# Sliding-window scores over 96 keys for each block of 32 tokens, and the last output product in two column halves

### Which function is being tuned?

```
xn = layernorm(x)                                  # x: 2 x 1024 x 256
q, k, v = xn Wq^T, xn Wk^T, xn Wv^T                # 16 query heads, 4 key heads, 128 wide
q, k = rope(rms_norm(q)), rope(rms_norm(k))
scores = q k^T / sqrt(128), kept where 0 <= t - s <= 64, else -inf
s = softmax(scores) v Wo^T                         # 2 x 1024 x 256
# a small net on the last token only
thought = layernorm(xn)[:, -1] agg_w + agg_b
4 times: thought += gelu(layernorm(thought) d1_w + d1_b) d2_w + d2_b
y = layernorm(xn + sigmoid(xn gate_w + gate_b) * (thought bc_w + bc_b))
out = x + s * silu(y)
```

### What does the change do?

A tile's tokens are taken in four blocks of 32, each with a window of 96 keys. The four score products of a step then have 96 moving columns instead of 128, and the mask addition, maximum, exp and division cover 384 columns instead of 512. The probabilities are still laid out as four groups of 128 columns, with the 32 unused columns of each group set to zero once at the start, so that X and C keep their sizes (Va and Vb change their roles by halves). The mask is loaded as four small DMAs and put together on GpSimd by five copies. For step 7 the output product goes by two halves of 128 columns into two banks of their own (R:1, R:0); tile 2's gate product and the addition of x run over the sum of the other three steps (so:2, then fin:2 on GpSimd), and each half is then multiplied (rs), added (rf) and stored by its own DMA, one issued by SP and one by ACT. The orders of all engines, the banks and the slots are changed too: among others the copies xTe:0, kTe:0, pTe:0 and pTe:1 go from DVE to ACT, and gst:1 comes ahead of gy:2.

```diff
 PE_ORDER = units("""
-    warm:0 warm:1 warm:2 xT:1 warm:3 rep:0 Ka:1 xT:2 warm:4 Ka:2 K:1 K:2 mean:0 Q:0 var:0 Q:4 V:2 Q:5 aggm:0 kT:2
-    Q:1 mean:1 xT:0 V:1 var:1 T:4 K:0 d1:0 Q:7 Q:3 d2:0 T:1 G:1 d2T:0 Q:2 mean:2 kT:0 G:2 var:2 T:7 T:3 Q:6 kT:1 T:5
-    d1:1 S:3 S:4 d2:1 T:2 S:5 d2T:1 S:2 mean:3 T:6 S:1 var:3 T:0 S:6 X:3 S:0 d1:2 X:4 C:3 X:2 C:4 X:5 S:7 d2:2 O:4
-    d2T:2 C:5 mean:4 X:6 C:2 var:4 X:0 O:5 C:0 d1:3 X:7 X:1 O:0 C:7 d2:3 C:1 d2T:3 O:2 bc:0 O:1 C:6 O:3 O:6 O:7
+    warm:0 warm:1 warm:2 xT:1 warm:3 rep:0 Ka:1 xT:2 warm:4 Ka:2 K:1 K:2 mean:0 Q:0 var:0 Q:4 V:2 Q:5 kT:2
+    aggm:0 Q:1 mean:1 xT:0 V:1 var:1 T:4 K:0 d1:0 Q:7 Q:3 d2:0 T:1 G:1 d2T:0 Q:2 mean:2 G:2 kT:0 var:2 T:7 T:3
+    Q:6 kT:1 T:5 d1:1 S:4 S:3 d2:1 T:2 S:5 d2T:1 S:2 T:6 mean:3 S:1 T:0 var:3 S:6 X:3 S:0 d1:2 X:4 C:3 X:2 C:4
+    S:7 X:5 d2:2 O:4 d2T:2 C:5 mean:4 X:6 C:2 var:4 X:0 O:5 C:0 X:1 d1:3 X:7 O:0 C:7 d2:3 C:1 d2T:3 O:2 bc:0 C:6
+    O:1 O:3 O:6 R:1 R:0
 """)
 
 ACT_ORDER = units("""
-    xTe:1 xTe:2 ksq:1 ksq:2 qsq:0 qsq:4 ve:2 qsq:5 kTe:2 qsq:1 ve:1 qTe:4 ve:0 ksq:0 gelu:0 qsq:7 qsq:3 trow:0
-    rows:0 qTe:1 gate:1 qsq:2 gate:2 qTe:3 qsq:6 qTe:5 gelu:1 trow:1 exp:3 exp:4 qTe:0 exp:2 exp:5 pTe:4 gelu:2
-    exp:6 trow:2 exp:0 exp:1 pTe:6 exp:7 cTe:0 pTe:7 gelu:3 cTe:7 trow:3 cTe:1 cTe:6 silu:1 silu:2
+    xTe:1 xTe:2 ksq:1 ksq:2 qsq:0 qsq:4 ve:2 kTe:2 qsq:5 qsq:1 xTe:0 ve:1 ksq:0 ve:0 gelu:0 qsq:7 qsq:3 trow:0
+    qTe:1 rows:0 qsq:2 kTe:0 qTe:4 gate:1 qTe:3 gate:2 qsq:6 qTe:5 gelu:1 trow:1 exp:3 exp:4 qTe:0 exp:2 exp:5
+    pTe:4 gelu:2 exp:6 trow:2 exp:0 exp:1 pTe:6 pTe:0 exp:7 cTe:0 pTe:1 pTe:7 gelu:3 trow:3 cTe:7 cTe:1 cTe:6
+    silu:1 silu:2
 """)
 
 DVE_ORDER = units("""
-    stats:1 xn:1 stats:2 xn:2 wplus:0 cen:0 tab:0 tab:1 krot:2 fve:0 kcos:2 qrot:0 ft:0 kadd:2 qcos:0 aggv:0 qadd:0
-    qrot:4 stats:0 agg:0 qcos:4 krot:1 xn:0 qadd:4 qrot:5 xTe:0 cen:1 qcos:5 fve:1 qadd:5 kcos:1 ft:1 tab:2 kadd:1
-    qrot:1 zz:0 qcos:1 krot:0 qadd:1 kcos:0 kadd:0 qrot:7 qcos:7 qadd:7 qrot:3 th:0 qcos:3 gbias:1 qadd:3 cen:2
-    kTe:0 gbias:2 fve:2 qTe:7 qrot:2 qcos:2 ft:2 qadd:2 kTe:1 qrot:6 zz:1 qcos:6 msk:3 qadd:6 mx:3 msk:4 qTe:2 mx:4
-    th:1 msk:5 cen:3 rinv:3 qTe:6 msk:2 fve:3 mx:2 rinv:4 mx:5 ft:3 pTe:3 msk:0 rinv:2 msk:6 zz:2 rinv:5 mx:6 cTe:3
-    mx:0 pTe:2 cTe:4 pTe:5 msk:7 msk:1 mx:7 rinv:6 mx:1 th:2 rinv:0 norm:0 cen:4 rinv:1 cTe:5 cTe:2 fve:4 pTe:0
-    rinv:7 ft:4 zz:3 pTe:1 th:3 bcv:0 hb:0 gu:1 gu:2 gy:1 gy:2 gst:1 gst:2 gz:1 gz:2 gg:1 so:1 gg:2 so:2 fin:2
+    stats:1 xn:1 stats:2 xn:2 wplus:0 tab:0 cen:0 tab:1 krot:2 fve:0 kcos:2 qrot:0 qcos:0 kadd:2 ft:0 aggv:0
+    qadd:0 qrot:4 stats:0 agg:0 qcos:4 krot:1 xn:0 qadd:4 qrot:5 cen:1 qcos:5 qadd:5 fve:1 tab:2 kcos:1 ft:1
+    qrot:1 kadd:1 zz:0 qcos:1 krot:0 qadd:1 kcos:0 kadd:0 qrot:7 qcos:7 qadd:7 qrot:3 th:0 qcos:3 qadd:3 gbias:1
+    cen:2 gbias:2 fve:2 qrot:2 ft:2 qTe:7 qcos:2 qadd:2 kTe:1 qrot:6 zz:1 qcos:6 qadd:6 msk:3 msk:4 mx:3 qTe:2
+    mx:4 th:1 msk:5 mx:5 cen:3 rinv:3 qTe:6 msk:2 rinv:4 mx:2 fve:3 ft:3 pTe:3 msk:0 rinv:2 msk:6 mx:0 rinv:5
+    mx:6 zz:2 cTe:3 cTe:4 pTe:2 pTe:5 rinv:6 msk:1 mx:1 th:2 msk:7 rinv:0 norm:0 cen:4 cTe:5 cTe:2 fve:4 mx:7
+    rinv:1 rinv:7 ft:4 zz:3 th:3 bcv:0 hb:0 gu:1 gu:2 gy:1 gst:1 gy:2 gst:2 gz:1 gz:2 gg:1 so:1 gg:2 so:2 rs:1
+    rs:0 rf:1 rf:0
 """)
 
 POOL_ORDER = units("""
-    lrs:1 lrs:2 kr:1 kr:2 root:0 rq:0 kmul:2 rq:4 qmul:0 lrs:0 rq:5 qmul:4 rq:1 root:1 qmul:5 kmul:1 kr:0 qmul:1
-    rq:7 kmul:0 qmul:7 rq:3 qmul:3 rq:2 root:2 qmul:2 rq:6 qmul:6 norm:3 root:3 norm:4 norm:2 norm:5 norm:6 norm:1
-    root:4 norm:7 grs:1 grs:2 fin:1
+    lrs:1 lrs:2 kr:1 kr:2 root:0 rq:0 kmul:2 rq:4 qmul:0 lrs:0 rq:5 qmul:4 root:1 qmul:5 rq:1 kr:0 kmul:1 qmul:1
+    rq:7 kmul:0 qmul:7 rq:3 qmul:3 root:2 masks:0 rq:2 qmul:2 rq:6 qmul:6 norm:3 root:3 norm:4 norm:2 norm:5
+    norm:6 norm:1 root:4 norm:7 grs:1 grs:2 fin:1 fin:2
 """)
 
 SP_ORDER = units("""
-    vcopy:2 vcopy:1 store:1 store:2
+    vcopy:2 vcopy:1 store:1 half:0
 """)
 
...
-K_SLOTS = [[2, 1], [0]]
-T_SLOTS = [[0], [4, 1, 3, 2], [5, 6], [7]]
-PROB_SLOTS = [[3, 5, 0], [4, 1], [2, 6, 7]]
-PT_SLOTS = [[3, 2, 0, 7], [4, 5, 6], [1]]
-CT_SLOTS = [[3], [4, 5, 0, 7], [2], [1, 6]]
+K_SLOTS = [[1], [2, 0]]
+T_SLOTS = [[0], [1, 3], [5, 6], [4, 7, 2]]
+PROB_SLOTS = [[3, 5, 0, 7], [4, 1], [2, 6]]
+PT_SLOTS = [[3, 7], [5, 6], [4, 2, 0, 1]]
+CT_SLOTS = [[3], [4, 5, 0, 1], [7], [2, 6]]
...
-        maskt = sb("maskt", [128, TILES, 2, 128], BF16)
+        mask_in = sb("mask_in", [128, 2, 2, 128], BF16)
+        maskt = sb("maskt", [128, 1 + 4, KEYS], BF16)
...
-        gsl = gg = so = res = silu_s
+        gsl = gg = res = silu_s
+        so = [silu_s[:, 0], gate_s[:, 1]]
...
+        def windows_of(s):
+
+            held = prob[:, slot(PROB_SLOTS, s)]
+            return bass.AP(tensor=held.tensor, offset=held.offset, ap=[held.ap[0], [256, 2], [128 + BLOCK, 2], [1, KEYS]])
+
...
-                return (qT[:, i].rearrange("p (u h t) -> p h u t", u=2, h=G),
-                        bank_of("T", i)[:, :].rearrange("p (h u t) -> p h u t", u=2, h=G))
+                return (qT[:, i].rearrange("p (u h t) -> p h u t", u=BLOCKS, h=G),
+                        bank_of("T", i)[:, :].rearrange("p (h u t) -> p h u t", u=BLOCKS, h=G))
...
-            sp.dma_start(maskt[:, :, :, :], masks).then_inc(l_mask, 16)
+            for h in range(G):
+                sp.dma_start(mask_in[BLOCK * h:BLOCK * h + BLOCK, :, :, :],
+                             masks[0:64, 0].rearrange("(a t) u k -> t a u k", a=2)).then_inc(l_mask, 16)
...
-                    sp.dma_start(Vb[0:64, i - 1], Va[0:64, i - 1]).then_inc(l_vlow[i - 1], 16)
+                    sp.dma_start(Vb[64:128, i - 1], Va[0:64, i - 1]).then_inc(l_vlow[i - 1], 16)
                     if i < TILES:
-                        sp.dma_start(Vb[64:128, i], Va[64:128, i - 1]).then_inc(l_vup, 16)
+                        sp.dma_start(Vb[0:64, i], Va[64:128, i - 1]).then_inc(l_vup, 16)
                 if kind == "store":
                     after_wide(sp, "fin", i)
-                    sp.dma_start(out[i - 1], res[:, i - 1]).then_inc(st_out[i - 1], 16)
-            for n in (1, 2):
-                sp.wait_ge(st_out[n - 1], 16)
+                    sp.dma_start(out[i - 1], res[:, i - 1]).then_inc(st_out[0], 16)
+                if kind == "half":
+                    after_dve(sp, "rf", i)
+                    sp.dma_start(out[1][:, half_of(i)], res[:, 1, half_of(i)]).then_inc(st_out[1], 16)
+            for k in range(3):
+                sp.wait_ge(st_out[k], 16)
 
...
-                keys = kTb[:, j, 128 * (n - 1):128 * (n - 1) + 192].rearrange("p (a c) -> p a c", c=64)
-                windows = [keys[:, 0:2][:, ::-1, :], keys[:, 1:3]]
-                for u in range(2):
-                    for b in range(2):
-                        c = 2 * u + b
-                        last = nc.tensor.matmul(bank[:, 128 * c:128 * c + 128].rearrange("p (a c) -> p a c", a=2),
-                                                qT[:, s, 128 * c:128 * c + 128], windows[u], start=True, stop=True)
+                for u in range(BLOCKS):
+                    first = 128 * (n - 1) + BLOCK * u
+                    last = nc.tensor.matmul(bank[:, KEYS * u:KEYS * u + KEYS], qT[:, s, 128 * u:128 * u + 128],
+                                            kTb[:, j, first:first + KEYS], start=True, stop=True)
                 last.then_inc(pe["S"], 1)
...
-                turned = bank_of("C", s)[:, :].rearrange("p (h u t) -> p u h t", h=G, u=2)
-                probs = pT[:, slot(PT_SLOTS, s)].rearrange("p (u h t) -> p u h t", h=G, u=2)
-                for u in range(2):
-                    last = nc.tensor.matmul(turned[:, u], (Vb, Va)[u][:, n - 1, DH * j:DH * j + DH], probs[:, u], start=True,
-                                            stop=True)
+                turned = bank_of("C", s)[:, :].rearrange("p (h u t) -> p u h t", h=G, u=BLOCKS)
+                probs = pT[:, slot(PT_SLOTS, s)].rearrange("p (u h t) -> p u h t", h=G, u=BLOCKS)
+                for a in range(2):
+                    last = nc.tensor.matmul(turned[:, 2 * a:2 * a + 2], (Vb, Va)[a][:, n - 1, DH * j:DH * j + DH],
+                                            probs[:, 2 * a:2 * a + 2], start=True, stop=True)
                 last.then_inc(pe["C"], 1)
...
+            def project_half(k):
+                j = LAST % KV
+                after_copy(eng, "cTe", LAST)
+                eng.wait_ge(l_wo[j], 16)
+                bank_free(eng, "R", k)
+                for h in range(G):
+                    last = nc.tensor.matmul(bank_of("R", k)[:, 0:128], cT[:, slot(CT_SLOTS, LAST), 128 * h:128 * h + 128],
+                                            Wo[:, G * j + h, half_of(k)], start=(h == 0), stop=(h == G - 1))
+                last.then_inc(pe["R"], 1)
 
...
-                for c in range(4):
-                    last = nc.scalar.activation(prob[:, b, 128 * c:128 * c + 128],
```

(102 more changed lines are left out.)

### What does the profiler show before the change?

The page is one execution under the profiler, slowest core; times in us unless marked ns, Lnnn a source line. Parts: engine busy times, 40 slices in busy tenths (PEclk is TensorE's granted clock), DMA queues, the critical chain, the costliest instruction groups (busy, mean ns, idle before and its releaser), DMA issues.

```text
span 86.8 us, 1641 instructions; the slowest of 8 cores (85.1 to 86.8 us)
## 1 busy us (share of the span) xinstructions
PE 81.0 (93%) x488; PEld 56.1 (65%) x488; DVE 64.0 (74%) x161; ACT 47.1 (54%) x189; POOL 41.2 (47%) x72
## 2 busy tenths in 40 slices
PE   5897899999999999999999999999999999999950
PEld 5772445446453427575678996887996776888830
DVE  1405029999999999999999999999891500577960
ACT  2310177537555998244618999899981565102300
POOL 4142219999994879792634283800475000004230
PEclk9999999999999999999999999999999999999999
DMA  0589999998999999400000000000000000000003
GB/s 25 60 248 388 250 283 312 310 351 319 355 339 256 285 358 309 110 0 0 0 8 0 0 0 0 0 8 4 0 0 0 0 0 0 8 4 0 0 17 104
DMA packets 4059, 10.21 MB, mean 118 GB/s; under 512 B 593, under 2 KB 1682, under 8 KB 3794
## 3 DMA queue, kind: packets, MB, share of 16 engines
q1 hardware_dynamic: 4048, 10.11, 38.4%
q10 hardware_dynamic: 2, 0.00, 0.0%
HBM read 9.45 MB, written 0.26 MB: 112 GB/s over the span
## 4 chain that ended last, share of the span: by engine, by line
PE 73%; DVE 13%; DMA 6%; issue 3%; SPq 1%; ACT 0%; DVEq 0%
PE bank L533 16%; PE bank L397 12%; PE bank L497 8%; PE bank L522 8%; DMA xt<-x 6%; PE bank L505 5%; PE bank L481 5%; PE net L573 5%; PE net L590 5%; PE bank L418 3%; PE bank L407 2%; DVE bank L896 2%; DVE t L887 1%; DVE t L903 1%; DVE sq L929 1%
## 5 line engine op out<-in xcount | busy, mean ns | idle before, releaser
L397 PE MATMUL bank<-Wq,xT 128*128 128x512 f32 x32 | 15.2, 603 | 0.0
L656 ACT ACTIVATE junk<-bank 128x128 bf16<-128x128 f32 (+1 forms) x44 | 11.5, 277 | 6.7 <-PE bank L397 4.5
L533 PE MATMUL bank<-Wo,cT 128*128 128x256 f32 x64 | 14.9, 381 | 0.0
L533 PEld LDWEIGHTS bank<-Wo,cT 128*128 128x128 f32 x64 | 11.8, 190 | 1.9 <-issue 0.4
L781 POOL TENSOR_TENSOR prob<-prob,rinv 128x512 f32<-128x512 f32 x7 | 7.3, 1047 | 10.7 <-DVE rinv L1035 10.4
L676 ACT ACTIVATE prob<-bank,nb 128x128 f32<-128x128 f32 x32 | 11.3, 383 | 0.1
L770 POOL TENSOR_TENSOR t<-t,rq 128x512 f32<-128x512 f32 x8 | 8.3, 1039 | 4.8 <-DVE t L903 4.6
L656 ACT ACTIVATION_READ_ACCUMULATOR junk<-bank 128x1 f32 (+1 forms) x44 | 9.2, 208 | 0.0
L397 PEld LDWEIGHTS bank<-Wq,xT 128*128 128x128 f32 x32 | 5.6, 190 | 5.4 <-issue 5.4
L737 POOL TENSOR_TENSOR rq<-sse,neghalf 128x4 f32<-128x4 f32 x8 | 8.3, 1039 | 0.6
L497 PE MATMUL bank<-kTb,qT 128*128 128x128 f32 x64 | 8.4, 277 | 0.0
(11 more groups left out here) (123 smaller groups left out, 166.9 us busy)
## 6 DMA issues: line engine op xcount, KB each, us to landing
Wq<-wq SPq DMA_DIRECT2D x4, 512.0 KB, 10.6
Wo<-wo SPq DMA_DIRECT2D x4, 512.0 KB, 18.3
d_s<-d1w SPq DMA_DIRECT2D x1, 1024.0 KB, 10.9
d_s<-d2w SPq DMA_DIRECT2D x1, 1024.0 KB, 13.2
Wk<-wk SPq DMA_DIRECT2D x2, 256.0 KB, 5.7
Wv<-wv SPq DMA_DIRECT2D x1, 512.0 KB, 6.9
rows_s<-rows SPq DMA_DIRECT2D x1, 512.0 KB, 17.3
Vb<-Va SPq DMA_DIRECT2D x3, 128.0 KB, 11.5
```

Of the source, the lines that this page charges most:

```text
L397: last = nc.tensor.matmul(dst, xT[:, n, c, :], w[:, c, :], start=(c == 0), stop=(c == DC - 1))
L533: last = nc.tensor.matmul(projected(n), cT[:, slot(CT_SLOTS, s), 128 * h:128 * h + 128], Wo[:, G * j + h, :], start=(s == first_of(n) and ...
L656: last = nc.scalar.activation(junk[rows_, at % 2, 128 * h:128 * h + 128], bank_of(of, i)[rows_, 128 * h:128 * h + 128], ACT.Square, accum_ ...
```

### How fast was the old version?

| | |
|---|---|
| time, median of 3 runs | 89.14 us (88.35 to 89.32) |
| the profiled execution's own time | 88.56 us |
| its span on the slowest core | 86.8 us (cores 85.1 to 86.8) |
| mean granted clock | 0.996 to 1.000 |
| PE, PEld busy | 81.0, 56.1 us |
| DVE, ACT, POOL busy | 64.0, 47.1, 41.2 us |
| chain that ended last | PE 73%, DVE 13%, DMA 6%, issue 3% |

### What was expected?

TensorE was taken to bound the kernel from 22 us on, with VectorE nearly as full and shrinking too. Sum: 89.14 - 1.8 (score products) + 0.1 (end) = 87.4 us, 8 in 10 between 86.2 and 89.0.

### What happened to the run time?

Run time went up by 1.6%.

| | before | after |
|---|---|---|
| time, median of 5 runs | 88.71 us | 90.43 us |
| ratio to before, 95% interval | | 1.016 (1.0102 to 1.0218) |
| the profiled execution's own time | 88.56 us | 90.19 us |
| its span on the slowest core (all cores) | 86.8 us (85.1 to 86.8) | 88.5 us (86.2 to 88.5) |
| PE, DVE, ACT, POOL busy | 81.0, 64.0, 47.1, 41.2 us | 81.8, 63.3, 47.9, 41.8 us |

The kernel became 1.6% slower, where 87.4 us and 2% less had been forecast. The ratio leaves out two of the five runs of after (101.71 us, with one die at granted clocks of 0.83 to 0.86, and 91.71 us) as slow ones, and of one set of experiments, on a chip that held most cores at 0.85, before too (101.28 us there), only the cores near clock 1.00 are read.

What follows compares the result with a forecast made beforehand.

Steps and rivals of the forecast that it cites:

- The forecast gain of 1.8 us: TensorE, score products: eight steps save 8 x 0.225 = 1.8 us, all on the chain.
- the weight load does not hold them there: Score products on TensorE: at 96 moving columns the four take three quarters, 0.67 us instead of 0.90, not held by weight load.
- the small net's product with two moving columns: Evidence on weight load: its two records took 0.12 us, less than 0.17 us of a 96-column product.
- A term put at nothing: the new orders: Engine lists: four copies go from VectorE to ScalarE, which has 6.8 and 3.5 us free; no cost for reordering.
- The rival in the prediction: Small net and gate: chain does not shorten, TensorE waits at mean, var, d1; end 0.6 us longer; 89.7 us; slower 0.08.
- VectorE shrinks by 3 to 4 us: VectorE over the span: a quarter fewer mask and maximum columns, four copies moved to ScalarE; 3 to 4 us less.
- the mask copies on GpSimd are harmless: GpSimd: mask copies, about 1 us estimated, fall where it has 4 us free.
- The end: After bc: so:2 waits for gg:2, GpSimd adds x, two rf follow; gst:1 returns about 0.4 us; 0.1 us worse.
- the rival's 0.6: Rival's claim for the end: the POOL addition and the two rf lengthen it by 0.6 us; slower 0.08.

### Why was the prediction wrong?

**The main cause.** The change was forecast to be 2% faster and came out 1.6% slower (1.0102 to 1.0218). The forecast gain of 1.8 us was never there, and the new orders of the engines ahead of the scores put TensorE about 0.9 us behind. Both are shown. With the blocks of 96 keys alone, in the orders of before, the stretch from the first product of the small net to bc took 63.12 us against 63.20, and the kernel 1.0057 of before (0.9977 to 1.0138). With the new orders, banks and buffers alone, on the work of before, it took 1.0332 (1.0269 to 1.0395), that stretch 65.65 us: under the new orders, where TensorE waits for other engines, the blocks give 1.4 us back. With the new kernel whole and only the early part of the four lists put back, that stretch fell from 64.29 to 63.38 us and the time from 1.016 to 1.0071 (1.0029 to 1.0114).

**The step that failed: "the weight load does not hold them there".** The prediction had the four score products of a step go from 0.90 to 0.67 us with their moving columns. They took 0.86, and instead of 1.8 us the start of bc gained 0.08. With 64 moving columns they still took 0.85, and with 96 of 128 stationary columns beside 96 moving ones 0.68: it is the stationary side that sets their pace, at 0.112 us from one record to the next (two records make a product), with 128, 96 or 64 moving columns. Only the first record of a group of four products is mostly shorter with fewer moving columns, which makes 0.107 us on average. The prediction took the small net's product with two moving columns as its proof: 0.12 us in the chain of waits for two records, so a load could cost no more than 0.06. That row was misread: a part of what the tiny product costs stands in the row behind it. The timeline of TensorE in before shows it:

```profile
12.03 0.28 PE L550 MATMUL net<-colv,mean_w 128*128 128x2 f32 x2
12.17 1.96 PE L397 MATMUL bank<-Wq,xT 128*128 128x512 f32 x4
13.97 0.28 PE L554 MATMUL net<-sq,mean_w 128*128 128x2 f32 x2
...
15.91 1.88 PE L397 MATMUL bank<-Wv,xT 128*128 128x512 f32 x4
17.63 1.45 PE L397 MATMUL bank<-Wq,xT 128*128 128x512 f32 x3
```

Four records of 512 columns take 1.72 us from start to start (15.91 to 17.63), but 1.80 us behind the small product (12.17 to 13.97). The small product thus costs 13.97 - 12.03 - 1.72 = 0.22 us, or 0.11 a record, and that was to be had from the rows of before. At 128 moving columns load and stream happened to be level (0.112 us from record to record; for the stream about 0.107, estimated from 0.43 us for 512 columns), which is why the score products of before gave no sign of it. The Trainium skill, "TensorE: Matmul & The Clock Gate", section "LDWEIGHTS (loading the stationary operand)", gives a load as about the number of columns divided by 1.2, in ns, which makes an estimated 107 for 128 columns and 80 for 96. The traces come within 5 ns of it, with 112 and 85 ns from record to record.

**A term put at nothing: the new orders.** The prediction counted the moved copies as a relief for VectorE and gave the new lists no price. They cost TensorE 0.9 us ahead of the scores: with the early part of before's four lists put back into the new kernel, bc started 63.38 us after the first small product instead of 64.29. Which moves do it is shown in part. With VectorE's early list alone put back, the small net's product d1:0 was on time again (14.85 us after the first small product instead of 15.53), but bc was not (64.09). In every kernel with the new GpSimd list a VectorE addition of 8 columns, between d1:0 and d1:1, took 0.86 us on the cores at full clock (once 1.76), and in every kernel with the old one 0.17. GpSimd's list was never put back by itself.

**The rival in the prediction.** It held that the chain of the small net and the gate does not shorten, so that TensorE waits at mean, var and d1 for what it saved. TensorE did wait at var and d1, but it had saved nothing: 0.34 us at d1:0, 0.21 at d1:2, 0.22 at var:2, and 0.27 and 0.45 us at the turns xT:0 and kT:0, which are no part of that chain. The net effect of these, 1.09 us from the first small product to bc, is less than their sum of 1.49, as before had about 0.25 us of idle time of its own there and the units now stand in another order. The lists made the first of them: VectorE came to the rotation of step 0 before ScalarE had its squares and waited 0.23 us, so that xn:0 came 0.3 us later, and it took fve:1 and with it ft:1 behind qadd:5.

**That VectorE shrinks by 3 to 4 us.** Mask and maximum fell from 685 and 670 to 556 and 548 ns, 2.0 us over the eight steps. In all VectorE fell by 0.7 us only, from 64.0 to 63.3, although copies had left it. With the blocks alone its busy time was 62.2 us, and with the new orders alone, copies moved, 64.6: the saving of the blocks came, and the orders took it back. Of that, 0.7 us is the addition of 8 columns that took 0.86 us instead of 0.17; the rest is not accounted for. It did not matter for the forecast gain, as TensorE had nothing to give.

**That the mask copies on GpSimd are harmless.** They took 1.1 us, as estimated, and with the early orders put back and the copies in place TensorE reached all its small products up to d1:1 when it had in before. The four mask DMAs are another matter, which the prediction left out: they took 2.1 to 3.1 us to issue where one had taken 0.4 to 0.9, the last Wq went out about 2 us later (with the blocks alone at 11.1 to 13.4 us instead of 9.3 to 11.6), and with the blocks alone in the orders of before four of eight cores then waited 0.6 to 1.8 us for it. In the changed kernel itself one core of eight waited for it, 0.55 us, as TensorE gets there 0.7 us later anyway. What it costs in time stays open: with the mask DMAs moved behind Wq, and the early orders put back, the waits went and the time did not fall, with an interval of 0.9% on either side.

**The end.** It was forecast as 0.1 us worse. It took 9.20 us from bc to the last addition on five cores against 9.28, the slowest core among them, and 9.7 us on the three others, where VectorE waited 0.44 us for GpSimd's grs:2. This held on the slowest core; on the three others the end grew by 0.4 us, between the forecast and the rival's 0.6.

### What carries over to other kernels?

Before counting on a narrower moving side, price a product as the larger of its stream and the load of its stationary side, and read the load from start to start across the product behind a tiny one, not from the tiny one's own row; where the two are level, narrowing the moving side gave next to nothing (0.86 us for 0.90), and narrowing both paid (0.68); the stationary side alone was not tried, and by the same rule it would be held by the stream. Where all engines run fixed lists close to full, a moved unit is not free because its engine has slack on average: follow each moved unit to the product that waits for it, and look at what the engine beside it holds at that moment. When small DMAs are added, put them behind the large ones that have a deadline; here this took away the waits, though no gain in time could be measured.

### What did the runs show of the hardware?

- A float32 product of 128 stationary columns cost 0.22 us with 128 moving columns, 0.215 with 96 and 0.21 with 64, in rows of four; 96 stationary and 96 moving columns cost 0.17 us. From record to record it was 0.112 us in the first three cases and 0.085 in the last.
- A VectorE addition of 128 x 8, both inputs in SBUF, took 0.17 us with GpSimd idle. Begun 0.27 us into a GpSimd operation of 1.00 us on 64 x 4, it took 0.86 us and ended 0.13 us after it. Begun 0.33 to 0.38 us into a GpSimd operation of 1.0 us on 128 x 4, it took 0.17 us on every core. What decides between the two stays open.
- A VectorE operation on 128 x 2 took 0.16 us alone and 0.97 us when it began 0.09 us into GpSimd's multiplication of 128 x 512; it ended with that one. So a tiny operation can last as long as the large one beside it:

```profile
35.54 1.04 POOL L770 TENSOR_TENSOR t<-t,rq 128x512 f32<-128x512 f32 x1 [0.44 <-DVE t L903]
35.63 0.97 DVE L929 SCALAR_TENSOR_TENSOR sq<-cent 128x2 f32<-128x2 f32 x1
```

- The Trainium skill, "SBUF — State Buffer", section "Who interferes with whom", says that a VectorE instruction with two SBUF inputs contends with a GpSimd instruction that reads SBUF. The traces agree for the 0.97 and the 0.86 us, and do not for the 0.17 us beside the operation on 128 x 4, where both engines read SBUF as well.
- Four mask DMAs of 32 KB, with two runs of 512 bytes for each partition, took 1.8 to 3.8 us to issue in all, over the cores of all kernels that have them; the single one of 128 KB took 0.4 to 0.9 us.
- Behind 2.4 us of idle time the granted clock of TensorE was at the 1.2 GHz level for 2.8 us; behind waits of up to 1.8 us it stayed at 1.00.
